# Experts of a fused attention and expert-layer kernel spaced 6 attention steps apart instead of 7

## What was changed

The distance between the bases of successive experts goes from 7 steps to 6. The distances of the stages within one expert stay as they are. The last expert's base moves from step 74 to 67, its down product from 85 to 78, its scatters from 86 to 89 to 79 to 82. The gathers of expert `e + 2` now fall on the steps 12 to 15 of expert `e`, those of its scatters; its token search falls on step 10 of expert `e` instead of 12, and the scaling of expert `e + 1` on step 11 instead of 12. All else is the same.

```diff
         MARK, RANK, PLACE, SPREAD, SLOT_META = 20, 21, 22, 22, 23
         FIRST_EXPERT = 25
-        SPACING = 7
+        SPACING = 6

         FIND, SCALE, TURN, GATE_UP, GATED, DOWN, SCATTER = -2, 5, 6, (7, 9), (8, 10), 11, 12
```

## The computation

```python
xn = _layernorm(x, axis=-1)
x = x + _L0_attn_ref(xn, ...) + _L0_ffn_ref(xn, ...)

# attention
h = x @ W1 + b1                       # q, k, v for 16 heads
w = einsum('bhqd,bhkd->bhqk', q, k) / dk
w = softmax(w * mask - (1.0 - mask) * NEG_BIG, axis=-1)
a = einsum('bhqk,bhkd->bhqd', w, v)
return a @ Wp + bp

# experts: each takes the 512 tokens with its highest scores
scores = softmax(xt @ wg, axis=-1)
top_scores, sel = top_k(scores.T, 512)
routed = xt[sel.reshape(-1)] * top_scores.reshape(-1, 1)
h = silu(einsum('ecd,edh->ech', routed, w1)) * einsum('ecd,edh->ech', routed, w3)
routed_out = einsum('ech,ehd->ecd', h, w2)
out = zeros_like(xt).at[sel.reshape(-1)].add(routed_out)
```

## The kernel as it stood

| | |
|---|---|
| median of 3 runs | 256.28 us (253.48 to 261.11) |
| profiled execution, its own time | 253.16 us |
| its span | 251.4 us |
| busy: PE, DVE, ACT, POOL | 78%, 64%, 49%, 40% |
| mean granted clock of TensorE | 0.87 |
| chain that ended last | PE 44%, DVE 28%, ACT 8%, issue 7%, POOL 5%, DMA 4% |

### One profiled run, no edit

The page is one execution under the profiler, slowest core; times in us unless marked ns, Lnnn a source line. Parts: engine busy times, 40 slices in busy tenths (PEclk is TensorE's granted clock), DMA queues, the critical chain, the costliest instruction groups (busy, mean ns, idle before and its releaser), DMA issues.

```text
span 251.4 us, 5057 instructions
## 1 busy us (share of the span) xinstructions
PE 196.0 (78%) x1833; PEld 136.8 (54%) x1833; DVE 162.0 (64%) x459; ACT 123.6 (49%) x277; POOL 101.7 (40%) x104
## 2 busy tenths in 40 slices
PE   6478767887766886985998877969869959999860
PEld 2368435655544663574475564657555835866530
DVE  4994886686687777457565757755774575854023
ACT  8642445786662444544453554435544533555720
POOL 6830042000003155108828628568258387371800
PEclk9975555599796879998899999997999997999995
DMA  6123433526265134215645417454364364030366
GB/s 196 26 63 123 130 114 120 155 74 205 74 182 169 63 102 118 72 31 129 143 122 89 112 54 151 108 134 82 83 163 73 69 151 80 14 35 11 33 154 190
DMA packets 30076, 26.36 MB, mean 105 GB/s; under 512 B 3460, under 2 KB 27172, under 8 KB 29988
## 3 DMA queue, kind: packets, MB, share of 16 engines
q1 hardware_dynamic: 24420, 21.72, 28.9%
q0 software_dynamic: 5632, 4.33, 12.6%
HBM read 18.29 MB, written 8.45 MB: 106 GB/s over the span
## 4 chain that ended last, share of the span: by engine, by line
PE 44%; DVE 28%; ACT 8%; issue 7%; POOL 5%; DMA 4%; POOLq 1%; DVEq 0%; ACTq 0%
PE pv_ps L1256 6%; PE gate_ps L1296 6%; DVE row_m L887 6%; PE gate_ps L1305 5%; PE up_ps L1298 3%; POOL expert_sum L552 3%; ACT sides L675 3%; DMA expert_sum<-y_sb,tok_index 3%; DVE before L983 2%; DVE tok_local L987 2%; PE up_ps L1282 2%; PE nat_ps L1210 2%; DVE qk_rest L789 2%; PE gate_ps L1112 2%; DVE xg_scaled L998 2%
## 5 line engine op out<-in xcount | busy, mean ns | idle before, releaser
L683 ACT ACTIVATE probs<-tr_ps 128x512 f32<-128x512 f32 x96 | 56.2, 593 | 39.6 <-PE tr_ps L1235 22.4
L552 POOL DMA_INDIRECT expert_sum<-y_sb,tok_index x32 | 51.1, 1598 | 54.3 <-ACT y_sb L662 47.0
L887 DVE TENSOR_REDUCE row_m<-nat_ps 128x2 f32<-128x512 f32 (+1 forms) x96 | 65.2, 683 | 6.8 <-PE nat_ps L1212 5.2
L540 POOL DMA_INDIRECT xg<-token_table,tok_index x32 | 33.3, 1039 | 20.3 <-DVE tok_index L989 11.1
L1256 PE MATMUL pv_ps<-probs,v_aug 128*32 128x128 f32 (+1 forms) x512 | 30.0, 356 | 0.5 <-ACT probs L683 0.5
L1023 DVE SCALAR_TENSOR_TENSOR silu<-tanh_g,gate_ps 128x512 f32<-128x512 f32 x16 | 11.0, 687 | 25.9 <-ACT tanh_g L697 25.8
L1210 PE MATMUL nat_ps<-k_aug,q_aug 72*128 72x128 bf16 x128 | 25.1, 247 | 0.9 <-DVE row_m L887 0.5
L1212 PE MATMUL nat_ps<-k_aug,q_aug 128*128 128x128 bf16 x128 | 25.4, 249 | 0.0
L1228 PE MATMUL tr_ps<-q_aug,k_aug 128*128 128x128 bf16 x128 | 23.3, 235 | 1.5 <-DMA q_aug<-mT 1.1
L1230 PE MATMUL tr_ps<-q_aug,k_aug 75*128 75x128 bf16 x128 | 23.3, 234 | 0.0
L1256 PEld LDWEIGHTS pv_ps<-probs,v_aug 128*32 128x32 f32 x512 | 14.1, 115 | 10.9 <-issue 2.7
(11 more groups left out here) (202 smaller groups left out, 369.2 us busy)
## 6 DMA issues: line engine op xcount, KB each, us to landing
q_aug<-qk_parts SPq DMA_DIRECT2D x48, 96.0 KB
k_aug<-qk_parts SPq DMA_DIRECT2D x48, 96.0 KB
qk_parts<-qk_parts_sb SPq DMA_DIRECT2D x24, 128.0 KB
w_sb<-w SPq DMA_DIRECT2D x24, 128.0 KB, 2.2
token_table<-xn SPq DMA_DIRECT2D x4, 272.0 KB, 2.9
x_nat<-x SPq DMA_DIRECT2D x4, 256.0 KB, 3.6
expert_sum<-x SPq DMA_DIRECT2D x4, 256.0 KB, 3.3
xg<-token_table,tok_index POOLq DMA_INDIRECT x32, 2.7
```

Source lines behind the costliest of these rows:

```text
L540: pool.indirect_dma_start(out=xg[:, e % 2, s, :], out_offset=None, in_=table[:, :], in_offset=bass.IndirectOffsetOnAxis(ap=tok_index[:, e, ...
L552: pool.indirect_dma_start(out=acc[:, :], out_offset=bass.IndirectOffsetOnAxis(ap=tok_index[:, e, s:s + 1], axis=0), in_=y_sb[:, e % 2, s, ...
L683: act.activation(probs[:, s % 6, :], tr_ps[s % 2][:], ACT.Exp).then_inc(exp_up, 1)
L887: dve.tensor_reduce(dst, nat_ps[v % 2][:].rearrange("p (h k) -> p h k", h=heads), AX_X, ALU.max).then_inc(nat_max, 1)
```

## On the chip

New time over old: 0.968, so faster.

With a spacing of 6 the kernel takes 247.9 us (median of 4 runs, 246.4 to 250.4); the kernel before took 256.7 us beside it (253.5 to 261.1). The ratio is 0.968, with an interval of 0.958 to 0.978: faster by 3.2%. The prediction was 251.3 us, in a range of 246 to 257.

The account below looks back on a forecast made before the run. The prediction took TensorE, with the waits the common step order puts into it, as the bound. Periods save 13 us, exposed steps cost 9.5, the end gains about 1.5: together 5, so 251.3 us, range 246 to 257.

Parts of the forecast that it names:

- TensorE and the waits that the order of steps puts into it: While experts run: TensorE busy 13.9 to 14.7 us of a 16.6 to 18.1 us period, idle 2.7 to 3.4.
- A period: Expert loop: scaling runs under the down product, TensorE idle shrinks to some 2.2 us; 17.4 to about 15.5, seven save 13.
- That 1.1: About 1.1 us of TensorE work a step, giving about 13.3 us of it in a period of 6 steps.
- The seven exposed steps: Attention steps alone behind the last expert: 1.1 us each without natural-order scores, an estimated 1.4 with them; 9.5 back.
- the search's product would wait for the gated result: Token search in the expert loop: its product must wait for the same step's gated result; no separate size given.
- The end: Kernel's end: scatters long done, sums no longer held back, one add and one small store remain; about 1.5 us less.
- The rival: Expert loop: interleaved GpSimd gathers and scatters may need 17 us, kernel ends at 262; slower by over 2% given 0.10.
- The sum of the terms: Whole kernel: net 3.5 us from periods less exposed steps, plus about 1.5 at the end; together 5 us, 251.3.

## Looking back

### Why the prediction was right, and where its terms were off

The main cause of the measured 3.2% (256.7 to 247.9 us) is that VectorE's scaling of the next expert's rows moved from behind the token search to beside the down product. Before, search and scaling stood in one step, and TensorE waited 11.9 us in all for the scaled rows before it could transpose them; with spacing 6 that wait is 2.6 us. Moving the scaling alone one step ahead, at the old spacing of 7, gave as much: 246.4 us against 256.3 (0.963), the wait at 1.7 us, a period at 15.86 instead of 16.94 us. Putting the scaling one step later at spacing 6 brought the wait to 8.4 us and gave 252.1 us. That gives back 4.2 of the 8.8 us. Of the others 1.8 are the shorter end of the kernel; what remains is what other waits gave (one of TensorE for VectorE's work on the next queries fell from 6.3 to 1.4 us) less what new ones took, and no run takes these apart.

1. That TensorE and the waits that the order of steps puts into it bind the kernel was right. Busy times changed by less than 2 us an engine; from the first search product to the last product of probabilities and values TensorE's idle time fell by 5.5 us and its busy time rose by 0.4. The Trainium skill, Perfetto Trace Analysis, section Tensor Engine Instruction, says that VectorE, ScalarE and GpSimd take their instructions strictly first in, first out. The traces agree: the scaling, whose operands were there, ran only when its turn came, at 151.59 us behind the search and two attention instructions, or at 146.76 us when it was placed ahead of the search.

2. A period was to fall from 17.4 to 15.5 us, so that seven of them save 13: direction and cause right, the size short. A period measured from down product to down product fell from 16.94 to 14.51 us, 17.05 us for seven. Of these, 6.6 us are idle time of TensorE, 0.94 a period, where about 0.8 were foreseen. The other 10.5 are its work, which left the periods with the seven steps: 1.5 us a period, where the prediction took off 1.1. That 1.1 was misread: in the kernel before it is the length of a step without natural-order scores behind the experts, whose work was 0.88 us (8.83 in ten steps), while the steps that left the periods hold those scores. For the same steps run alone the prediction itself took 1.4 us.

3. The seven exposed steps were to cost 9.5 us: 8.0 measured, 18.69 us behind the last expert instead of 10.67.

4. That the search's product would wait for the gated result was right: 4.2 us in six times, at most 0.8 each.

5. The prediction had no term for the stretch of the first expert, which became 4.0 us longer. Of this 1.3 us are idle time of TensorE and 2.7 busy time, at a granted clock of 0.86 instead of 0.93; 0.4 of them are the third expert's search product, which fell behind this stretch before. Another execution in the same order, up to a late load of the sums, needed 31.1 us there instead of 33.0, so that part of the 4.0 is spread. With spacing 6 the stages of an expert always meet the same steps of a 12-step batch, and in every second period the token search falls on the step in which VectorE must free the shared bank of the attention output for the next query product. TensorE waited 7.0 us for that in three places, before 2.4. Behind the first of them, the down product took 3.50 us against about 2.0 in six others, and the granted clock was 0.70 in the 5.7 us behind the wait. Taking the attention output ahead of the search removed the wait and gave 237.7 us (0.924); starting the experts three steps later gave 237.9 us, while the same three steps at spacing 7 gave nothing (257.0 against 257.2 us). So the phase of spacing 6 did not bring the gain; it held a larger one back.

6. The end was to gain 1.5 us: 1.84 by the traces, from the last matrix product to the end 3.83 us instead of 5.67. With the load of the sums held back until attention's last exponential it was 6.1 us, the three adds again ending behind the last product.

7. The rival, that GpSimd's scatters and gathers set the period at 17 us, did not come, but the loop is close. Four of seven times the scatters waited for the previous expert's to land, 10.0 us in all, and those four started 14.2 to 14.9 us after the ones before. The scaling waited for a gather once, 0.8 us. With the attention output taken first, six of seven waited, 15.1 us in all, and the groups followed each other at 14.4 us in the mean while the down products did so at 13.9: there the loop had begun to fall behind. No run shows the period that it sets alone.

The sum of the terms said 5 us. The spans differ by 5.4, but in the profiled execution of the changed kernel the common beginning, the same program, took 1.6 us more; without that it is 7.0. The medians differ by 8.8 us. Which part of the gap between 7.0 and 8.8 is spread between executions (253.5 to 261.1 us before) stays open. That the sum came so near is partly luck: the periods saved 4.1 us more than foreseen and the exposed steps cost 1.5 less, and the first expert's stretch took 4.0 back.

### What to carry to other kernels

When several engines run one fixed order of steps, look in each step for the engine that does two independent things in a row while another waits for the second; moving the second ahead, under a long product, gave here as much as the new spacing did. A spacing that divides the length of the other pattern, as 6 divides 12, makes a collision come back every second time: list which stages meet which steps, and try the order within the step or a shift of the start before judging the spacing. Account for first period, middle, exposed steps and tail separately, since a gain in one can hide a loss in another.

### What the runs showed of the hardware that was not expected

The waits for the attention output cost more than their length. These are two stretches of the changed kernel, in these columns (us, busy times of PE, PEld, DVE, ACT and POOL, PEclk, DMA share, GB/s):

```profile
109.00:113.20 4.20, 1.28 (x19) 0.87 (x16) 3.57 (x9) 1.20 (x2) 0.89 (x1) 1.00 0.17 51
113.20:118.90 5.70, 5.70 (x44) 5.06 (x45) 2.74 (x8) 1.96 (x4) 0.38 (x2) 0.70 0.09 19
```

TensorE was busy 1.28 us of the 4.2 us from 109.0 on, and in the 5.7 us that followed its granted clock was 0.70, partly 1.2 GHz and not 2.4; the 16 products of the down projection there took 3.50 us. In the periods of the kernel that takes the attention output ahead of the search the granted clock was 1.00, and the seven periods became 6.5 us shorter (95.08 against 101.54) with 4.4 us less idle time (6.90 against 11.31), the rest being busy time. The Trainium skill, TensorE: Matmul & The Clock Gate, Part 1, What's actually happening, says that the clock is set by how busy TensorE has been recently; these rows agree.
